# A decoder layer on one core: the routing stage's stores, weight loads and splits placed elsewhere

**Profile.** How to read it: one execution, slowest core, us unless ns; L and a number is a source line. 1 busy time by engine, 2 the same in 40 slices (tenths; PEclk the granted TensorE clock), 3 DMA queues, 4 the chain that set the end, 5 groups by cost and what they waited for, 6 DMA issues and landing times. The chain is left out here.

```text
span 1652.2 us, 33234 instructions
## 1 busy us (share of the span) xinstructions
PE 1477.3 (89%) x8665; PEld 1192.3 (72%) x8666; DVE 1046.5 (63%) x3146; ACT 764.9 (46%) x2010; POOL 664.3 (40%) x842
## 2 busy tenths in 40 slices
PE   5899999999999999869998799978643999999997
PEld 5788888888888888747776677757642666666665
DVE  4777777777777777756888888886653323333332
ACT  3777777777767677733322323202321332222232
POOL 2011111111111111036886388843665555555553
PEclk9999999999999999979999999985555999999999
DMA  5544434343444343634124011115993555555552
GB/s 160 128 110 107 102 80 102 87 101 90 102 102 102 89 101 90 213 127 145 52 55 155 13 52 57 52 32 179 243 228 80 98 99 99 95 97 98 101 101 44
DMA packets 89776, 172.22 MB, mean 104 GB/s; under 512 B 26384, under 2 KB 26384, under 8 KB 88656
## 3 DMA queue, kind: packets, MB, share of 16 engines
q1 hardware_dynamic: 63584, 122.46, 27.8%
q0 software_dynamic: 18176, 35.80, 12.1%
q10 hardware_dynamic: 7920, 12.93, 3.2%
HBM read 78.10 MB, written 44.79 MB: 74 GB/s over the span
## 5 line engine op out<-in xcount | busy, mean ns | idle before, releaser
L1135 PE MATMUL ps_y<-pairs,taps 128*128 128x288 f32 x1280 | 311.1, 406 | 5.4 <-ACT q_g L1201 3.2
L1135 PEld LDWEIGHTS ps_y<-pairs,taps 128*128 128x128 f32 x1280 | 242.9, 190 | 73.2 <-issue 6.2
L853 ACT ACTIVATE probs<-neg_scores,neg_max 128x256 f32<-128x256 f32 x512 | 255.3, 505 | 25.6 <-DVE neg_max L654 25.4
L654 DVE CUSTOM_DVE_ANT_0 neg_scores<-ps_scores,alibi 128x256 f32<-128x256 f32 x512 | 194.9, 418 | 89.8 <-PE ps_scores L519 60.9
L863 ACT ACTIVATE probs_t<-ps_probs_t 128x512 f32<-128x512 f32 x208 | 124.0, 596 | 131.3 <-PE ps_probs_t L530 131.3
L1606 POOL DMA_INDIRECT out<-y_row,back x72 | 113.2, 1572 | 175.4 <-DMA out<-y_row,back 140.6
L530 PE MATMUL ps_probs_t<-ident,probs 128*128 128x128 f32 x1024 | 158.8, 279 | 9.7 <-ACT probs L853 9.7
L403 POOL COPY inv_wide<-inv_sum 128x512 f32<-128x512 f32 x32 | 20.6, 673 | 317.3 <-DVE inv_sum L670 317.3
L1993 DVE TENSOR_TENSOR st_lo<-ps_x,st_hi 128x512 fp32r<-128x512 f32 x72 | 49.8, 691 | 145.9 <-ACT st_hi L1784 145.8
L530 PEld LDWEIGHTS ps_probs_t<-ident,probs 128*128 128x128 f32 x1024 | 123.9, 143 | 23.5 <-ACT probs L853 10.1
L1166 ACT ACTIVATE q_ring<-q_g 128x512 f32 (+1 forms) x64 | 40.1, 630 | 213.7 <-DVE ps_y L1246 213.6
(11 more groups left out here) (198 smaller groups left out, 3578.7 us busy)
## 6 DMA issues: line engine op xcount, KB each, us to landing
q_stack<-q_hi SPq DMA_DIRECT2D x128, 128.0 KB, 2.3
k_stack<-k_hi SPq DMA_DIRECT2D x128, 128.0 KB, 2.3
taps<-kernel_pad SPq DMA_DIRECT2D x64, 256.0 KB, 3.1
x_in<-in_x SPq DMA_DIRECT2D x16, 512.0 KB, 3.6
q_stack<-q_lo SPq DMA_DIRECT2D x64, 128.0 KB, 2.3
k_stack<-k_lo SPq DMA_DIRECT2D x64, 128.0 KB, 2.3
x_rows<-x_mid SPq DMA_DIRECT2D x16, 512.0 KB, 3.0
ctx_g<-in_ctx_t SPq DMA_DIRECT2D x2, 4096.0 KB, 12.2
```

Source lines behind the costliest of these rows:

```text
L654: last = dve.tensor_tensor_reduce(neg_scores[h % 2][:, tt, :], ps_scores[h % 2][:, tt, :], alibi[h % 2][:, P - P * tt:P - P * tt + T], -Q_ ...
L853: last = act.activation(probs[h % 2][:, tt, :], neg_scores[h % 2][:, tt, :], ACT.Exp, bias=neg_max[par][:, h, tt:tt + 1], scale=-1.0, accu ...
L1135: last = pe.matmul(ps_y[par][:, lc, :].rearrange("p (b q) -> p b q", b=GB)[:, :, 0:PAIRS], taps[r][:, block_cols:block_cols + P], pairs[r] ...
```

**Timings so far.**

| what | value |
|---|---|
| median of 3 runs | 1651.71 us (1643.85 to 1652.3) |
| profiled execution, its own time | 1653.92 us |
| profiled execution, span of the trace | 1652.2 us |
| busy in the span | PE 89%, PEld 72%, DVE 63%, ACT 46%, POOL 40% |
| mean granted TensorE clock | 0.931 of full speed |
| DMA over the span | 172.22 MB, mean 104 GB/s |

**Reference program.**

```python
x = x + attention(layernorm(x))                # 16 heads, softmax, ALiBi
x = x + gated_convolution(ctx, ctx, layernorm(x))   # long causal convolution of ctx products, times x
hs = layernorm(x).reshape(4096, 512)
logits = hs @ router_gate.T                    # 8 experts
scores, idx = top_k(softmax(logits), 2); scores /= scores.sum(-1)
for e, token in pairs(idx):                    # 8192 pairs of token and expert
    gate, up = split(hs[token] @ gate_up[e])   # 512 -> 2 x 256
    x[token] += score * ((up * silu(gate)) @ down[e])   # 256 -> 512
```

**Modification.**

1. **Store of the first group.** The first group's 16 tiles of x_res go to out in one 4 MB DMA that ACT issues in the second group's convolution, just behind turn_q of its head 0. In the routing, SP stores only the second group's 16 tiles, four at a time in the steps e = 0 to 3, behind the w_half loads of the step.
2. **w_down.** It gets a place of its own behind x_res. Experts 0 to 5 are loaded by six DMAs of 0.5 MB that ACT issues in the first group's convolution, right behind its load of x_res and turn_q of head 0. Experts 6 and 7 are loaded by SP at the start of the routing, ahead of the router's weights.
3. **GpSimd only scatters.** DVE forms both halves of w_gu_lo.
4. **Next rows.** The four rows of batch b + 2 are normalised one at a time between the dependent steps of the second choice of batch b, not ahead of route_batch. The wait for the stores is one for all four stores of batch b, ahead of the first of these rows. DVE waits for the second group's 1/sigma (m_rstd) only from round 1 on.
5. **Buffers.** xn_c, w_half, srow, y_row and st lie over ctx_g; xn_g of the convolution lies in prods. The eight batches are written out, with no loop.

```diff
+                    if g == 0:
+                        for e in range(NE - 2):
+                            act.dma_start(w_down[:, e, :, :], down[e].rearrange("(c p) n -> p c n", p=P))\
+                               .then_inc(w_down_load, 16)
+                    else:
+                        act.wait_ge(x2_ready, GT + X2_START)
+                        act.dma_start(out_tiles[:, 0:GT, :], x_res[:, 0:GT, :]).then_inc(x2_stored, 16)
                     quads(act, lambda k, r: head_step(g, k, r))
...
             def _(sp):
+                for e in (NE - 2, NE - 1):
+                    sp.dma_start(w_down[:, e, :, :], down[e].rearrange("(c p) n -> p c n", p=P)).then_inc(w_down_load, 16)
                 sp.dma_start(w_router[:], router_t.rearrange("(c p) n -> p c n", p=P)).then_inc(router_load, 16)
                 for e in range(NE):
-                    sp.wait_ge(n_ready, e * (NT // NE) + 1)
-                    if e:
-                        sp.wait_ge(x2_stored, e * 16)
-                    tiles = slice(e * (NT // X2_STORES), (e + 1) * (NT // X2_STORES))
-                    sp.dma_start(out_tiles[:, tiles, :], x_res[:, tiles, :]).then_inc(x2_stored, 16)
-                    sp.dma_start(w_down[:, e, :, :], down[e].rearrange("(c p) n -> p c n", p=P)).then_inc(w_load, 16)
+                    sp.wait_ge(n_ready, e * BATCH + 1)
                     for half in range(2):
                         if e:
                             sp.wait_ge(w_gu_ready[half], e)
                         sp.dma_start(w_half[half][:], gate_up[e].rearrange("(h c p) g f -> h p c (g f)", h=2, p=P)[half])\
                           .then_inc(w_half_load[half], 16)
+                    if e < NE // 2:
+                        sp.wait_ge(x2_stored, e * 16 + 16)
+                        tiles = slice(GT + e * X2_TILES, GT + (e + 1) * X2_TILES)
+                        sp.dma_start(out_tiles[:, tiles, :], x_res[:, tiles, :]).then_inc(x2_stored, 16)
...
-                def route_step(k, par, last):
-                    if not (first_round(k) and par == 0):
-                        e = batch_no(*batch_before(k, par))
-                        wait_apart(pool, w_gu_hi_ready, e * 2 + 2, passed)
-                        split_lo(pool, 1, e)
-                    scatter_pairs(k, par, last)
-
-                route_steps(pool, route_step)
-                pool.wait_ge(w_gu_hi_ready, 2 * NE)
-                split_lo(pool, 1, NE - 1)
+                route_steps(pool, scatter_pairs)
...
+                def n_row(k, par, i):
+                    t = batch_no(k, par) * BATCH + i
+                    buf = par * BATCH + i
+                    if not first_round(k):
+                        dve.wait_ge(nt_done, t + 1 - 2 * BATCH)
+                        if i == 0:
+                            dve.wait_ge(n_stored[par], k * (BATCH * 16))
+                    dve.tensor_scalar(xn_c[buf][:], row(x_res, t), all_moments[:, ds(t, 1), 0], all_rstd[:, ds(t, 1)],
+                                      ALU.subtract, ALU.mult).then_inc(n_ready, 1)
...
+                    def between(s, i):
+                        if s == 1 and not last_round(k):
+                            n_row(k + 1, par, i)
                         wait_apart(dve, route, b * ROUTE_OPS + steps[0], passed)
...
-                    if not last:
-                        n_rows(k + 1, par)
-                    route_batch(k, par)
+                    route_batch(k, par, last)
                     if not (first_round(k) and par == 0):
                         e = batch_no(*batch_before(k, par))
-                        dve.wait_ge(w_gu_hi_ready, e * 2 + 1)
-                        split_lo(dve, 0, e)
+                        for half in range(2):
+                            dve.wait_ge(w_gu_hi_ready, e * 2 + (half + 1))
+                            split_lo(dve, half, e)
```

More of the change, by code:

```diff
@@ L95, in build_decoder @@
         with ExitStack() as last_of_all:
-            w_down = sbuf("w_down", [P, NE, FC, E], scope=last_of_all)
+            with ExitStack() as routing:
+                xn_c = [sbuf(f"xn_c{i}", [P, E], scope=routing) for i in range(8)]
+                w_half = [sbuf(f"w_half{i}", [P, 2, 2 * FI], scope=routing) for i in range(2)]
+            srow = [sbuf(f"srow{i}", [P, E], scope=last_of_all) for i in range(6)]
+            y_row = [sbuf(f"y_row{i}", [P, E], scope=last_of_all) for i in range(4)]
+            st = [[sbuf(f"st_{part}{i}", [P, EC, P], F32R, scope=last_of_all) for part in ("hi", "lo")] for i in range(2)]
+            sbuf("ctx_g_rest", [P, T, EC], scope=last_of_all)
             w_gu_hi = sbuf("w_gu_hi", [P, NE, EC, 2 * FI], F32R, scope=last_of_all)
@@ L973, in build_decoder @@
             sbuf("x_res_place", [P, NT, E])
+            sbuf("w_down_place", [P, NE - 2, FC, E])
+            ctx_ring = [sb(f"ctx_ring{i}", [P, EC * GB, 2 * SD]) for i in range(2)]
+            q_ring = [sb(f"q_ring{i}", [P, EC * GB, 2 * SD]) for i in range(2)]
             q_g = sb("q_g", [P, EC, GB * T])
@@ L1315, in build_decoder @@
             with ExitStack() as routing:
-                xn_c = [sb_in(routing, f"xn_c{i}", [P, E]) for i in range(2 * BATCH)]
-                w_half = [sb_in(routing, f"w_half{i}", [P, 2, 2 * FI]) for i in range(2)]
                 xt_c = [sb_in(routing, f"xt_c{i}", [P, EC, P]) for i in range(2)]
@@ L1450, in route_steps, with stored_by @@
             def route_steps(eng, emit):
-                rounds(eng, ROUNDS, 2, lambda k, par, last: emit(k, par, last and par == 1))
+                for k in range(ROUNDS):
+                    for par in range(2):
+                        emit(k, par, k == ROUNDS - 1 and par == 1)
+            def stored_by(e):
+                return 16 if e < NE // 2 else (e - NE // 2) * 16 + 32
             def batch_after(k, par):
```

79 lines of the change are left out of this document (40 added, 39 removed).

**Outcome.** Faster: a run takes 1.1% less time than it did.

| what | before | after |
|---|---|---|
| median, same chip | 1651.12 us (1643.85 to 1652.3, 4 runs) | 1630.1 us (1625.41 to 1636.02, 4 runs) |
| ratio of the two, 95% interval | | 0.9888 (0.9865 to 0.9911) |
| profiled execution, own time and span | 1653.92, 1652.2 us | 1625.41, 1623.7 us |

The account below looks back on a forecast made before the run. The routing was taken as a ring of waits ended by GpSimd's last scatter, forecast at 1226 instead of 1255.1: 1653.9 - 29 = 1624.9 us, less 2.2 for the median, 1622.7. The case's own range was 1617 to 1628, the wider one 1611 to 1637.

Parts of the forecast that it names:

- What ends the routing: Routing: GpSimd's last scatter was said to end it, at 1226 us where it was 1255.1, 29 us less.
- C(0): Routing: end of chosen_b of batch 0, forecast at 1132.0 us where it was 1137.0 before.
- C(7): Routing: end of chosen_b of batch 7, forecast at 1209.7 us if no transfer is late; 1232.2 before.
- A turn: Routing: DVE's time per batch with rows and both splits, 11.3 us, hiding PE's 10.8 us; 13.6 a batch before.
- I take 2 us: Routing: total allowance for late store and w_half landings over six turns, between 0 and 7.5 us.
- with landings as before: Routing: case in which each turn is 1.1 to 1.3 us late, 7.5 over six turns, giving 1628 us.
- the queues are about as full as before: Routing traffic: 22.3 MB left of 29.63, in some 120 us, so 186 GB/s after 191.
- 0.6 us a split: Routing: a DVE split lengthens GpSimd's scatters beside it by this much; 14 splits, 8.4 us in all.
- Landings did not grow: Rival, routing: transfers land in 11 us instead of 9, 20 us late over six turns, total 1641; chance 0.13.
- the scatters were not held by rows and splits for their whole length: Rival, routing: DVE's rows and splits stop GpSimd throughout, 28.7 us, total 1642; chance 0.07.
- the one on ACT: Rival, convolution: ACT stands at six w_down loads, 76 us, PE loses 61, total 1684; chance 0.03.
- An issue takes 0.4 to 0.5 us: Convolution: ACT's price for issuing each moved transfer, so that the moved transfers would cost nothing there.

Follow-up runs that it names:

- e4: The changed kernel with the router's weights loaded ahead of the two w_down loads at the routing's start; 1623.8 us, ratio 0.9870 to the kernel before.
- e9: e5 with six w_down loads moved to the second group's convolution and four w_half buffers instead of two; 1620.1 us, ratio 0.9779 to the kernel before.
- e10: The kernel before with parts 3 and 4 alone (GpSimd only scatters, next rows inside the second choice, later 1/sigma wait); 1640.8 us, ratio 0.9914.
- e11: e10 with the eight batches written out, with no loop; 1641.5 us, ratio 0.9923 to the kernel before.
- e5: e4 with the second group's stores made one 4 MB store in step 0; 1628.2 us, ratio 0.9846 to the kernel before.
- e7: The kernel before with part 3 alone: DVE forms both halves of w_gu_lo, GpSimd only scatters; 1643.9 us, ratio 0.9952.
- e3: The changed kernel with all x_res stores and w_down loads back in the routing, router's weights first; 1624.2 us, ratio 0.9877 to the kernel before.
- e1: The changed kernel with part 3 undone: GpSimd forms half 1 of w_gu_lo again; 1636.2 us, ratio 0.9940 to the kernel before.
- e8: The changed kernel with st back behind w_gu_lo and hidden and hidden_t at the front over ctx_g; 1631.8 us in one run, no ratio.

**Why the prediction came out as it did.**

**What ends the routing was read rightly.** GpSimd's last scatter ended it: PE started 9.6 us behind it (10.0 forecast), the scatters began 3.5 us behind C(0) (3.1) and ended 15.3 behind C(7) (14.5). Part 3, alone or undone, is worth 8 to 9 us. (The longest wait in the table behind the earlier trace rows is not PE's but ACT's for ratio, 53.5 us; nothing in the sum rests on it.) The list of tiles came 11.3 us behind C(7), not 15.5 (the pair of splits at 1219.53 stood on its way and is included), and was no bound.

**C(0): 1132.0 forecast, 1134.0 measured.** The stage began 1.1 us later. The router's weights landed 5.5 us behind their issue. PE's first tile came 5.0 us later by the trace, 3.9 from the stage's start, where 2.5 was taken and 3.8 was the bound. Without it C(0) came 6.3 us earlier (e4), where 7.5 was forecast.

**A turn: 11.3 us forecast.** Turns without a late transfer are 10.5 to 10.8 us with rows and 9.6 to 9.9 without; PE is the bound there (in turn 3 of e9, from 1154.5 to 1165.2 us, it is busy for 10.31 of 10.70 us at the granted clock of 0.50, that is 1.2 GHz). DVE's own work, rows and second split included, fits within it. The prediction had DVE as the bound of such a turn, by 0.5 us over PE. The term was 0.5 to 1.2 us too high for each turn.

**"I take 2 us" for late landings was the step that failed.** Turns without a late transfer would make 10.8 + 4 x 10.6 + 9.6 + 9.9 = 72.7 us; the chain of the changed kernel is 82.6, so 9.9 us are late, above the upper bound of 7.5. Two signs that the prediction named say the same: PE's wait for chosen_b is 15.7 us and not under 10, and ACT's wait for w_half comes to 2.0 us for each of seven times, 7.2 at the most. The case "with landings as before" is off by more. e10 and e11 have the traffic and the places as before, and parts 3 and 4: the chain is 96.7 and 95.4 us there, that is 24.0 and 22.7 us late, where 7.5 were worked out from medians of the landings. The turns that were taken too long (77.7 in place of 72.7) made up for 5 of the missing 8, by luck: the chain was forecast at 79.7 us, and is 82.6. Behind it stands the reading that "the queues are about as full as before". In the earlier trace rows the two stretches of the routing have a DMA share of 0.78 and 0.80 but 277 and 180 GB/s. I took the share for a load which bytes make, and 186 GB/s for what the queues then carry. e5 and e9 show that what is late does not go with the bytes: with 4 MB taken from beside them, w_half is as late in e5 (ACT waits 15.8 us for it) and the rows' stores are in e9 (DVE waits 6.4 us for them). The median landings did fall (8.8 to 6.2 and 9.0 to 6.6 us); the late ones of batches 3 to 5 decide. Why they are late stays open.

**So the shorter chain came mostly from terms that the sum did not have.** The runs can be put in a row, each with one thing more than the one before it. By the traces the gathered tiles come 7.3 us earlier with part 3 (e7), 3.1 with part 4 (e10), 2.2 with the batches written out (e11), 10.7 with the places of the buffers (e3) and 6.7 with the moved traffic (e4); the router's weights behind w_down take 5.2 back. That makes the 24.8 us. Of the 12.6 us by which the chain is shorter parts 3 and 4 have none (95.2 before, 96.7 in e10), and the places have 9.7. The ratios put it differently: parts 3 and 4 have 0.86 of the 1.12%, the places 0.46, the moved traffic 0.07, the order of the router's weights takes 0.18 and writing out 0.09; of these steps only part 3, and parts 3 and 4 together, are clear of their intervals. What both show is that parts 3 and 4 gain and that they alone do not make the turns of 11 us which the sum had.

**DVE's splits and the scatters.** 0.6 us a split was forecast, 8.4 in all; it is 3.5 against e1 (3.6 against the 1012 ns of the earlier trace rows), and nothing in e7. Of 64 scatters 11 took over 1.1 us; a scatter beside a pair of splits took 1.75 us at 1148.00, its neighbour 0.97. The cost falls where the two meet: in every profile the scatters beside a split (0.2 us of it or more) took longer on the mean, 1.05 us in e7 and 1.16 to 1.44 in the others, than those beside neither a split nor a row, 0.98 to 1.00. The page of the Trainium skill that was weighed (SBUF — State Buffer, on the shared port pair) would have had none; its inference about tensor_tensor is not borne out by these rows, though the cost is small.

**The rivals.** Landings did not grow on the median, and the scatters were not held by rows and splits for their whole length; both were rightly the less likely, though the 9.9 us that were late lie midway between the sum's 2 and the 20 of the first. Of the one on ACT a part came true, by another mechanism:

**The moved transfers cost something.** "An issue takes 0.4 to 0.5 us", from the earlier trace rows, failed: six issues behind a 4 MB load in the same queue held ACT for 11.5 us. The rival had ACT wait until the load ahead has landed, 76 us in all. That is not what happened: the 4 MB load, issued at 745.98, landed at 760.20, and the last of the six issues ended at 758.41. In all seven profiles with these loads in this place the last issue ended 1.2 to 2.0 us before that landing. What sets the length of the hold is not shown. It lay within the cover of 14.5 us, so that PE lost 1.6 us in gaps, and the first group 2.1. This cost comes back in every profile: the group takes 157.4 to 158.9 us in the seven kernels with these six loads there, and 155.4 in the seven without. And what the transfers were moved out for gave little: e3 and e4 have the same time.

**What was not in the sum.** The places of the buffers, part 5 of the change, were priced at nothing. e11 against e3 gives them 0.5% of the time, and e8 shows 4 us of it to be the place of st. The larger part of it, in the routing, is not settled: the same transfers moved slower with the old places, and no run separates which buffer.

**Sum.** In the profiles the routing gained 24.8 us from its start to the gathered tiles, where 29 were forecast, the experts' stage 5, and the stages ahead lost 1. The forecast time of 1622.7 stands against a median of 1630.1, and 1624.9 against 1625.41 for the profiled execution. The last two agree because of the 5 us that nobody forecast, and because the profiled execution is the fastest of its four: that is luck. The median lies above the case's own range of 1617 to 1628.

**What to carry to other kernels.**

A DMA share near 1 does not say that bytes are the load: put GB/s beside it, and where the same share carries a third of the bytes, ask what slows the packets before moving bytes elsewhere. A median of landings hides the few late ones that a chain of turns has to wait for: look at each turn. Where an engine issues a series of loads behind 4 MB in its own queue, as ACT did here, look whether it is held, and put the series where the queue is empty. A change of places in SBUF is part of the change: price it by a run that moves the places alone.

**What the hardware showed that I had not expected.**

**Packets got slow, not many.** Two windows of e9, first with a 4 MB store, w_half and the rows' stores in flight, then behind the first scatters with the rows' stores and w_half alone:

```profile
1122.00:1138.00 16.00, 14.04 (x74) 13.71 (x72) 11.78 (x53) 3.79 (x7) 5.12 (x15) 0.50 1.05 406
...
1156.00:1166.00 10.00, 9.67 (x52) 9.58 (x52) 7.16 (x24) 4.11 (x7) 7.87 (x8) 0.50 1.11 123
```

The same full share moves 406 GB/s and then 123. I counted the 2 KB packets of the trace by the time that they took:

```
e9, stretch (us)   packets of 2 KB   over 0.5 us   mean of the others (ns)
1122 to 1140                  3551             0                         84
1156 to 1166                   592           103                        136
```

The median packet took 84 ns throughout; between 1100 and 1250 us 4.2% of e9's 2 KB packets took over 0.5 us each, up to 2.5, and had 28% of the time of all of them; in the changed kernel it is 3.2% and 23%. In its convolution, from 800 to 1090 us, there were 2 such among the 6463 of SP's queue. They appear in e9 only behind the first scatters, from 1145 us on (14 near the start of the stage, up to 1125 us, apart), but no run took the scatters away, so that scatters are their cause is not shown. The Trainium skill (DMA: Bandwidth & Descriptors, in the part on latency) gives the latency of HBM as 0.2 us on average and 2 us at high load; the trace agrees with the size of the long packets, but not with the condition, since at 406 GB/s there were none.

**A matmul depends on where its operand lies.** 420, 397 and 398 ns against 416, 393 and 392 with st at another place, at the same granted clock (0.97 to 1.00 in the windows of this stage).

**An issue can hold its engine.** Six issues of 0.5 MB took 11.5 us behind 4 MB in ACT's queue, and ended before that load had landed; with no such load ahead they took 3.2 us. The bytes alone do not set it: SP issued two 4 MB loads 0.45 us apart.
